# Second bias and rounding on VectorE, last group in quarters, taps loaded to their rows, in an audio layer of one core

## The diff under test

The second bias is no longer added by a matmul against a tile of ones. It is loaded beside the first bias, transposed with it, and added by VectorE in the instruction that rounds; ScalarE rounded before.

```diff
             def round_out(e, d):
-                act.wait_ge(fo_done, DC * e.n + d + 1)
-                after(act, ot_done, e.n)
-                nc.scalar.activation(rounded_t[:, d, :].rearrange("p (k l) -> p k l", l=LANE)[:, :, 0:BLOCK],
-                                     psB[:, d, 0:COLS].rearrange("p (k l) -> p k l", l=BLOCK),
-                                     ACT.Identity, bias=round_q[:, 0:1]).then_inc(q_ready, 1)
+                dve.wait_ge(fo_done, DC * e.n + d + 1)
+                after(dve, ot_done, e.n)
+                nc.vector.tensor_scalar(rounded_t[:, d, :].rearrange("p (k l) -> p k l", l=LANE)[:, :, 0:BLOCK],
+                                        psB[:, d, 0:COLS].rearrange("p (k l) -> p k l", l=BLOCK), b2_q[:, d:d + 1],
+                                        ROUND_Q, ALU.add, ALU.add).then_inc(q_ready, 1)
...
                 if stop == FC:
-                    nc.tensor.matmul(dst, b2_parts[:, d * P:(d + 1) * P], ones[:, :],
-                                     start=False, stop=True).then_inc(fo_done, 1)
+                    last.then_inc(fo_done, 1)
```

```diff
-LAST_PARTS = 2
+LAST_PARTS = 4
...
             def transpose_out(e):
                 pe.wait_ge(q_ready, DC * e.n + DC)
+                dst = tokens_C if e.n == NG - 2 else psA
```

```diff
-            sp.dma_start(taps[:, :], h0.partition_broadcast(P)).then_inc(h0_in, 16)
...
             load_half(0)
-            sp.wait_ge(x_lead[0], 16 * BLOCKS // 2)
             sp.dma_start(wqkv_raw[:, 0:2 * DC, :], wqkv_v[:, 0:2 * DC, :]).then_inc(qkv_in, 16)
-            sp.wait_ge(x_rest[0], 16 * BLOCKS // 2)
             load_half(1)
-            sp.wait_ge(qkv_in, 16)
             sp.dma_start(wqkv_raw[:, 2 * DC:3 * DC, :], wqkv_v[:, 2 * DC:3 * DC, :]).then_inc(wv_in, 16)
...
+            for side in range(2):
+                act.dma_start(own_taps[side * SIDE:(side + 1) * SIDE, :],
+                              h0[side * OWN:(side + 1) * OWN].partition_broadcast(SIDE)).then_inc(h0_in, 16)
+            act.dma_start(taps[:, :], h0.partition_broadcast(P)).then_inc(h0_in, 16)
...
+            nc.vector.tensor_tensor(first_placed, column_of.unsqueeze(1).broadcast_to(by_column),
+                                    number_of.unsqueeze(2).broadcast_to(by_column),
+                                    ALU.is_equal).then_inc(band_steps, 1)
+            dve.wait_ge(h0_in, 48)
...
-            for k in range(OWN):
-                last = nc.vector.tensor_scalar(first_placed[:, k, :], column_of, number_of[:, k:k + 1],
-                                               own_taps[:, k:k + 1], ALU.is_equal, ALU.mult)
+            nc.vector.tensor_tensor(first_placed, first_placed, own_taps.unsqueeze(2).broadcast_to(by_column),
+                                    ALU.mult).then_inc(band_steps, 1)
```

```diff
             def iteration(k):
...
                 residual(f)
-                remainders(e, 1)
+                round_out(e, 0)
                 moments_of(f, 1, h1[:, f.ring, :, :], h1_ready)
+                rests(k, 0)
+                round_out(e, 1)
                 slopes(k, 0)
...
             def opening():
                 g0, g1, g2 = Group(0), Group(1), Group(2)
+                transposed_b1()
                 pe.wait_ge(ones_made, 1)
-                keep_busy(psC[:, 0, 0:COLS], 13)
+                keep_busy(psC[:, 0, 0:COLS], 18)
                 lowpass_matrix()
-                transposed_b1()
+                keep_busy(psA[:, 0:2, :].rearrange("p b d -> p (b d)")[:, 0:COLS], 3)
                 half_low_pass(0)
+                keep_busy(psH[:, 1, 0:COLS], 3)
+                product_qk()
+                half_low_pass(1)
```

More of the change, by code:

```diff
@@ L329, in _ @@
         def _(pool):
+            nc.gpsimd.iota(number_of[:, :], [[1, OWN]], base=0, channel_multiplier=2,
+                           allow_small_or_imprecise_dtypes=True).then_inc(offsets_made, 1)
+            nc.gpsimd.iota(lane_offset[:, :], [[-2, LANE]], base=0, channel_multiplier=1,
+                           allow_small_or_imprecise_dtypes=True)
             nc.gpsimd.iota(tap_number[:, :], [[1, TAPS]], base=0, channel_multiplier=0,
[L332 to L335, removed]
                            allow_small_or_imprecise_dtypes=True)
@@ L338, in _ @@
                            allow_small_or_imprecise_dtypes=True).then_inc(offsets_made, 1)
+            pool.wait_ge(offsets_made, 2)
+            nc.gpsimd.affine_select(out=number_of[0:SIDE, :], in_=number_of[0:SIDE, :], compare_op=ALU.is_ge,
+                                    fill=float(-N), base=MID - 1, pattern=[[0, OWN]],
+                                    channel_multiplier=-1).then_inc(offsets_made, 1)
             nc.gpsimd.memset(ident[:, :], 0.0).then_inc(cleared, 1)
-            nc.gpsimd.iota(minus_row[:, :], [[0, 1]], base=0, channel_multiplier=-1,
-                           allow_small_or_imprecise_dtypes=True).then_inc(cleared, 1)
-            pool.wait_ge(cleared, 2)
+            pool.wait_ge(cleared, 1)
             nc.gpsimd.affine_select(out=ident[:, :], in_=ident[:, :], compare_op=ALU.not_equal, fill=1.0,
@@ L391, in opening @@
                 half_inverse_std(0, 0)
-                qk_high()
-                wv_high()
                 half_inverse_std(0, 1)
+                copy_wv_high()
+                inverse_std(g1, 0)
+                copy_qk_high()
                 half_inverse_std(1, 0)
-                inverse_std(g1, 0)
                 half_inverse_std(1, 1)
@@ L604, in opening @@
                 half_t(0)
+                copy_b1()
                 half_x1(1)
@@ L608, in opening @@
                 half_t(1)
+                half_v(0)
                 half_p(0)
-                half_v(0)
+                half_softmax(1)
                 w1_part(1)
-                half_softmax(1)
                 copy_y(g1, tokens_H)
+                square_w1()
+                half_v(1)
                 half_p(1)
-                half_v(1)
-                square_w1()
                 normalize(g1)
-                half_x2(0)
                 w2_part(0)
                 x1_high(g1)
+                x1_whole(g1)
+                half_x2(0)
                 half_x2(1)
-                x1_whole(g1)
+                w2_part(1)
+                copy_v(g1)
+                copy_t(g1)
                 copy_y(g2)
                 quantize(g0, 0)
-                w2_part(1)
-                copy_t(g1)
+                softmax(g1)
+                copy_p(g1)
                 quantize(g0, 1)
+                quantize(g0, 2)
                 normalize(g2)
[L629 to L632, removed]
                 quantize(g0, 3)
-                gelu_here(g0, 0)
-                gelu_next(g0, 0)
+                quantize(g0, 4)
                 x1_high(g2)
-                quantize(g0, 4)
                 x1_whole(g2)
                 quantize(g0, 5)
+                gelu_here(g0, 0)
                 quantize(g0, 6)
@@ L642, in opening @@
                 split_x2(g1)
+                gelu_next(g0, 0)
                 gelu_here(g0, 1)
@@ L648, in iteration @@
                 copy_t(f)
+                quantize(k, 0)
                 copy_v(f)
-                quantize(k, 0)
+                quantize(k, 1)
                 unquantize(e, 0)
-                quantize(k, 1)
                 softmax(f)
@@ L675, in closing @@
                 g5, g6, g7 = Group(NG - 3), Group(NG - 2), Group(NG - 1)
+                copy_v(g7)
+                copy_t(g7)
                 unquantize(g5, 0)
-                copy_t(g7)
-                copy_v(g7)
                 quantize(g6, 0)
@@ L695, in closing @@
                 gelu_next(g6, 1)
+                unquantize(g6, 0)
                 quantize(g7, 0)
-                round_out(g5, 1)
                 quantize(g7, 1)
-                unquantize(g6, 0)
                 quantize(g7, 2)
                 quantize(g7, 3)
+                gelu_here(g7, 0)
+                gelu_next(g7, 0)
                 quantize(g7, 4)
-                gelu_here(g7, 0)
+                unquantize(g6, 1)
                 quantize(g7, 5)
[L705 to L708, removed]
                 gelu_here(g7, 1)
                 gelu_next(g7, 1)
-                round_out(g6, 0)
-                round_out(g6, 1)
+                quantize(g7, 6)
+                quantize(g7, 7)
+                gelu_here(g7, 2)
+                gelu_here(g7, 3)
+                gelu_next(g7, 2)
+                gelu_next(g7, 3)
                 unquantize(g7, 0)
                 unquantize(g7, 1)
-                round_out(g7, 0)
-                round_out(g7, 1)
+                unquantize(g7, 2)
+                unquantize(g7, 3)
                 store_last_columns(g7)
@@ L744, in _ @@
-            last.then_inc(band_steps, 1)
+            dve.wait_ge(offsets_made, 3)
+            nc.vector.tensor_tensor(first_placed, column_of.unsqueeze(1).broadcast_to(by_column),
+                                    number_of.unsqueeze(2).broadcast_to(by_column),
```

(179 more changed lines are left out.)

126 lines of the change are left out of this document (49 added, 77 removed).

## The program it belongs to

```python
# x (32, 375, 256); w_qkv (768, 256); w1 (256, 1024); w2 (1024, 256)
h = two_levels_of_8_tap_low_pass_stride_2(x, h0)        # (32, 99, 256)
z = layernorm(h)
q, k, v = split(z @ w_qkv.T)
h = h + softmax(q @ k.T / 16) @ v                       # within each of the 32 sequences
z = layernorm(h)
u = round((z @ w1 + b1) * 256) / 256
u = interp(u, 33 breakpoints on [-4, 4], exact gelu)    # 0 below, identity above
u = round(u * 256) / 256
out = h + round((u @ w2 + b2) * 256) / 256
```

## Baseline

| | |
|---|---|
| time, median of 3 | 270.11 us (268.86 to 271.05) |
| profiled execution | 269.81 us, span 268.0 us |
| TensorE matmul busy | 248.4 us (93%) |
| VectorE busy | 213.4 us (80%) |
| ScalarE busy | 209.3 us (78%) |
| GpSimd busy | 41.3 us (15%) |
| mean granted TensorE clock | 0.986 of full |

### One profiled run, no edit

One profiled execution on the slowest core, in us unless ns is written; L12 is line 12 of the kernel. 1 busy time (PEld: TensorE's weight loads), 2 busy tenths in 40 slices (PEclk: granted clock), 3 DMA queues, 4 the chain that ended last, 5 costly groups with the idle time before them and its releaser, 6 DMA issues.

```text
span 268.0 us, 4286 instructions
## 1 busy us (share of the span) xinstructions
PE 248.4 (93%) x1533; PEld 222.6 (83%) x1533; DVE 213.4 (80%) x364; ACT 209.3 (78%) x307; POOL 41.3 (15%) x68
## 2 busy tenths in 40 slices
PE   5899769989999999999999999999999999999781
PEld 5566339978889997999799979999799998988780
DVE  6535785388999969998699959996899798999932
ACT  1147588896899869986999699988998898788530
POOL 5040312020006000420024002400060004000000
PEclk9599999999999999999999999999999999999999
DMA  5889738100063023601190018101000200002012
GB/s 144 246 274 311 205 106 253 35 0 2 0 196 90 1 61 100 187 4 49 25 272 2 14 50 263 23 0 61 4 0 4 61 0 2 0 0 63 0 47 74
DMA packets 21530, 21.63 MB, mean 81 GB/s; under 512 B 1038, under 2 KB 21252, under 8 KB 21509
## 3 DMA queue, kind: packets, MB, share of 16 engines
q1 hardware_dynamic: 21274, 21.24, 27.9%
q10 hardware_dynamic: 235, 0.11, 0.2%
HBM read 18.10 MB, written 3.24 MB: 80 GB/s over the span
## 4 chain that ended last, share of the span: by engine, by line
PE 74%; DVE 10%; ACT 8%; issue 3%; DMA 1%; POOLq 1%; POOL 0%; DVEq 0%; ACTq 0%
PE psH L1161 20%; PE psB L1246 13%; PE psB L1161 7%; PE psC L1161 6%; PE psC L1215 5%; PE psA L1182 4%; PE psA L1229 4%; PE psC L1191 2%; PE psB L1191 2%; ACT gl_h L414 2%; PE psA L1261 2%; DVE g L956 1%; DVE seg L963 1%; PE psC L1222 1%; ACT kq L501 1%
## 5 line engine op out<-in xcount | busy, mean ns | idle before, releaser
L1246 PE MATMUL psB<-gl_h,w_h 128*128 128x400 f32 x128 | 45.8, 358 | 2.7 <-ACT gl_h L414 2.7
L1161 PE MATMUL psH<-x_h,w_h 128*128 128x400 f32 x128 | 46.5, 364 | 1.6 <-ACT kq L501 1.5
L1161 PE MATMUL psH<-x_h,w_l 128*128 128x400 f32 x128 | 44.1, 344 | 0.0
L1246 PE MATMUL psB<-gl_h,w_l 128*128 128x400 f32 x128 | 44.0, 344 | 0.0
L1161 PE MATMUL psH<-x_l,w_h 128*128 128x400 f32 x128 | 43.9, 343 | 0.0
L501 ACT ACTIVATE kq<-psH,b_q 128x400 int32<-128x400 f32 x64 | 37.3, 594 | 4.4 <-PE psH L1161 3.1
L367 POOL TENSOR_TENSOR vareps<-moments,eps 128x4 f32<-128x4 f32 x14 | 11.6, 831 | 161.6 <-DVE moments L887 161.6
L1161 PEld LDWEIGHTS psH<-x_h,w_h 128*128 128x128 f32 x128 | 24.0, 188 | 7.9 <-issue 5.0
L956 DVE SCALAR_TENSOR_TENSOR g<-kq,g 128x1600 f32<-128x1600 int32 x16 | 29.2, 1825 | 0.5
L963 DVE SCALAR_TENSOR_TENSOR seg<-g 128x1600 int32<-128x1600 f32 x16 | 29.0, 1814 | 0.1
L949 DVE TENSOR_TENSOR g<-g 128x1600 f32<-128x1600 f32 x16 | 29.0, 1811 | 0.0
(11 more groups left out here) (154 smaller groups left out, 524.2 us busy)
## 6 DMA issues: line engine op xcount, KB each, us to landing
xs<-in_x SPq DMA_DIRECT2D x14, 512.0 KB, 5.7
xs<-in_x SPq DMA_DIRECT2D x7, 448.0 KB, 4.1
xs<-in_x SPq DMA_DIRECT2D x7, 384.0 KB, 7.4
out<-h SPq DMA_DIRECT2D x21, 100.0 KB
g<-in_L_ffn_w SPq DMA_DIRECT2D x2, 1024.0 KB, 7.5
xs<-in_x SPq DMA_DIRECT2D x4, 256.0 KB, 4.6
out<-h SPq DMA_DIRECT2D x7, 96.0 KB
seg<-in_L_attn_W_qkv SPq DMA_DIRECT2D x1, 512.0 KB, 3.8
```

The source lines that it names most:

```text
L1161: last = nc.tensor.matmul(dst, lhs(a, c), rhs(b, c), start=(n == 0), stop=(n == len(terms) - 1))
L1246: nc.tensor.matmul(dst, w[:, c, d * P:(d + 1) * P], gl_h[:, c, :], start=(c == 0 and w is w2_h), stop=False)
```

## A guess before measuring

It took TensorE as the bound from 60 to 215 us, and chains through several engines before 60 and after 228 us. 270.1 - 2.9 - 2.0 - 2.0 = 263.2 us; with 0.8 us kept back, 264.0 us, between 259.5 and 268.0 us.

## On the chip

Run time went up by 3.5%.

The changed kernel took 279.34 us, median of 4 (278.40 to 280.38), against 269.95 us: ratio 1.0349, 95% interval 1.0285 to 1.0412. It is 3.5% slower. The profiled execution has a span of 277.0 us against 268.0 us.

The account below looks back on a forecast made before the run.

Parts of the forecast that it names:

- 2.0 us at the end: End: quarters save 0.8 us on ScalarE and 1.5 us on TensorE; VectorE's total hardly falls; counted as 2.0 us.
- 2.0 us at the start: Start: 1.5 us from less VectorE work behind the taps' landing, and perhaps 0.5 us from dropped load waits and new order.
- a shorter chain behind the taps' landing: Start: of VectorE's 3.8 us before the low-pass matmuls, tap copies go and placing is mostly done ahead; about 1.5 us.
- dropped load waits and the new order: Start: may bring 0.5 us more, in a stretch where TensorE was busy for only 11.2 of 15 us.
- All are worth 2.9 us: Mostly middle: 16 second-bias matmuls go, each 0.18 us of TensorE's path, 14 of them before the last group; 2.9 us.
- VectorE 23.2 of 25.6 us: Middle: with 1.0 us of roundings added per iteration, VectorE's busy time was expected to stay below TensorE's.
- The last group's gelu in quarters: End: quarters halve ScalarE's 1.54 us rescaling and TensorE's sixteen closing matmuls; 0.8 and 1.5 us less.
- counted as harmless behind the lines: End: group 5's finish, 1.2 us of VectorE's work, moves behind the lines; group 6's roundings, 1.0 us, come in.
- The way to a slower kernel that was named: Middle and start: TensorE waits 1 us in each of 7 iterations, late taps; 272 us; slower by over 1%: chance 0.06.
- The rounding's size: Middle: rounding 128x400 on VectorE should take about 0.5 us, or 1.0 us an iteration, from 1.22 us for 128x1024.

## Review

### Why the prediction was wrong

The forecast was 264.0 us against 270.1 us before, by gains of 2.9 us from TensorE's work in the middle, 2.0 us at the end and 2.0 us at the start. The kernel took 279.34 us. None of the three gains arrived: the start lost most of the time, the end lost 2 us, and the middle gave nothing.

**The main cause was the start, and it was read as a gain.** The forecast expected 1.5 us from a shorter chain behind the taps' landing, if the taps landed no later, and 0.5 us from dropped load waits and the new order. The condition failed, and a second loss was not seen. The taps' loads had moved to ScalarE's queue, beside 2.6 MB of x and w_qkv whose loads now followed each other without waits: the 4 KB took 7.1 us from issue to landing instead of 2.9 us, and VectorE began with them at 9.1 us instead of 3.7 us. And TensorE's list now began with the transpose of the biases, which waited for the last small load until 9.67 us; 18 fillers, 6.1 us, stood behind it. So the low-pass matrix, which the first low pass of x needs, was made 8.4 us later (15.88 against 7.51 us). With the transpose alone put back behind the matrix the kernel took 277.2 us (ratio 1.026, against 1.035); with the taps' loads also ahead of the x loads it took 272.75 us (ratio 1.007). By the ratios the two edits take back 7.4 of about 9.4 us. How the delay of the taps is shared out between the changed queue, their place beside the x loads and the dropped waits was not tried. That there are three loads in place of one cannot be most of it, as moving the three was enough.

The Trainium skill, page "DMA: Bandwidth & Descriptors", section "Queues, rings and completion order", says that the queues of SyncE and ScalarE are rings on the same 16 DMA engines, not engines of their own, and that an engine takes turns between queues. The traces fit this: loads of 1 and 4 KB on ScalarE's queue took 4.1 and 7.1 us beside the x loads on SyncE's, and 2.3 and 3.4 us at the head of SyncE's queue. That the taking of turns is what delayed them no run shows.

**"All are worth 2.9 us" on TensorE: the work went, the time didn't.** The step was that two matmuls fewer in an iteration make it 0.36 us shorter, as TensorE was never idle. The bias matmuls are gone, but the iteration stayed at 28.6 us. The forecast held TensorE's busy time for the bound and compared only totals (VectorE 23.2 of 25.6 us; the iteration was in fact 28.6 us long). TensorE then waited 0.36 us in each iteration for VectorE's second rounding, as much as the two matmuls had taken. Between the end of the attention product and that rounding VectorE had 5.6 us of work and waits, TensorE 5.3 us of matmuls, so VectorE's order set this stretch. With that rounding moved ahead of the instruction before it, TensorE waited 0.4 us for the split of x2 instead, and the time stayed (ratio 1.034 against 1.035). So that wait alone was not the bound. Which loop across the engines bounds the iteration stays open: with the rounding on ScalarE, behind both gelus, TensorE waited 3.4 us for it in all and the time rose by 1.8 us.

**The end: the saving seems right, its price was missed.** The last group's gelu in quarters was to shorten ScalarE's and TensorE's last pieces by 2.3 us. From the last lines to VectorE's last instruction it took 4.9 us instead of 7.2 us, 2.4 us less. No run took the quarters back alone, so that they gave this is read from one trace on each side. VectorE needed 0.6 us more from the last group's transposes to those lines. But the finish of group 5 (VectorE's last sum for that group, which its stores wait for), counted as harmless behind the lines, held back stores: SyncE issued 8 stores of two earlier groups first, and the span ended 8.6 us behind VectorE's last instruction instead of 4.8 us. 0.6 - 2.4 + 3.8 is +2.0 us. With that finish alone put back, the end stage took 40.0 us instead of 41.8 us. That is still 0.3 us more than the 39.7 us before, as the finish put back costs VectorE about 1.1 us ahead of the last lines.

**The way to a slower kernel that was named was of the right kind and too small.** It had TensorE wait for the roundings and the taps come late, for 272 us. Both happened. The waits were 0.36 us an iteration and not 1 us; the late taps, with the transpose in front that it did not name, cost far more than the start's gain.

**The rounding's size** was taken as 0.5 us for 400 columns, from 1024 columns in 1.22 us; one took 0.62 us, which changes little.

### What to carry to other kernels

A list's first entry decides when everything behind it starts: put no instruction that waits for a small, non-urgent load ahead of work or fillers that wait for nothing, and issue the load that the first chain needs ahead of the bulk, not beside it. Taking matmuls from an engine that is busy for 100% of an iteration need not shorten it: here a handover of another engine came no earlier. Look for the next wait in each list, not at totals of busy time. When work is moved behind the last critical instruction, follow what it releases (here stores on one queue), as the span ends with those.

### What the runs showed of the hardware that was not expected

The 18 fillers took 0.34 us each at the start, 6.1 us in all, at a recorded granted clock of 1.00, while a matmul of the same shape takes TensorE's path for 0.18 us later on. Fillers in front of the critical work thus cost almost twice what the middle of the trace suggests. The cost also varied: in the profiles of the other kernels the same 18 took between 5.0 and 6.3 us, which can move the start by over 1 us where work waits behind them. The run with only the finish of group 5 put back made its matrix 0.86 us sooner than the changed kernel for this reason (its fillers took 5.0 us).

Where TensorE idled for little or no time between the fillers and the matrix, the clock stayed up: in the changed kernel the granted clock was 1.00 through the first products and the first low pass took 1.06 us. In the kernel before, TensorE idled for 2.2 us ahead of the matrix, the granted clock was 0.50 from 9 to 12 us, and the same low pass took 1.93 us. With the taps' loads first TensorE idled for only 0.7 us there, the granted clock stayed 1.00, the first low pass took 1.07 us, and the matrix was made at 7.9 us. With the bias transpose alone put back it idled for 4.2 us, and the low pass took 1.94 us at 0.50.
